# The low part of w and the products of Q's transform as VectorE operations of 1024 columns

### What is the reference?

```python
qf = jnp.fft.fft(q, axis=2)
kf = jnp.fft.fft(k, axis=2)
corr = jnp.fft.ifft(qf * jnp.conj(kf), axis=2).real
topk = int(C * np.log(L))                      # 9
w, idx = jax.lax.top_k(corr.transpose(0, 1, 3, 2), topk)
w = jax.nn.softmax(w, axis=-1)
...
x = x + jnp.tanh(g_xattn[0]) * _L0_xattn_ref(_layernorm(x, axis=-1), ctx_4096, ctx_4096)
x = x + jnp.tanh(g_ffn[0]) * _L0_ffn_ref(_layernorm(x, axis=-1), ...)
```

### What does the change do?

`wt_low` is one operation of 1024 columns where it was two of 512, and waits for both halves of the high part. `products` is two operations of 1024 columns where it was four of 512. Both halves of `correlate` wait for both products. The counts of the semaphores stay the same.

```diff
-            def wt_low(b, h):
-                dve.wait_ge(wt_hi, 2 * b + h + 1)
-                nc.vector.tensor_tensor(wtl[:, cols(h)], ps_b[:, cols(h)], wth[:, cols(h)].bitcast(FP),
-                                        ALU.subtract).then_inc(wt_lo, 1)
+            def wt_low(b):
+                dve.wait_ge(wt_hi, 2 * (b + 1))
+                nc.vector.tensor_tensor(wtl[:, :], ps_b[:, :], wth[:, :].bitcast(FP),
+                                        ALU.subtract).then_inc(wt_lo, 2)
 
             def products(b):
                 dve.wait_ge(q_mm, b + 1)
@@
                 if over(b, 1):
                     dve.wait_ge(wt_mm, 2 * b)
-                for h in range(2):
-                    nc.vector.tensor_tensor(c1[:, cols(h)], ps_a[:, cols(h)], kc[:, cols(h)],
-                                            ALU.mult).then_inc(prod_ab, 1)
-                    nc.vector.tensor_tensor(c2[:, cols(h)], ps_a[:, cols(h)], ks[:, cols(h)],
-                                            ALU.mult).then_inc(prod_ab, 1)
+                nc.vector.tensor_tensor(c1[:, :], ps_a[:, :], kc[:, :], ALU.mult).then_inc(prod_ab, 2)
+                nc.vector.tensor_tensor(c2[:, :], ps_a[:, :], ks[:, :], ALU.mult).then_inc(prod_ab, 2)
@@
                 if has(b):
-                    wt_low(b, 0)
-                    wt_low(b, 1)
+                    wt_low(b)
                 if has(b + 1):
                     products(b + 1)
@@
             def correlate(b):
                 for h in range(2):
-                    pe.wait_ge(prod_ab, 4 * b + 2 * (h + 1))
+                    pe.wait_ge(prod_ab, 4 * (b + 1))
                     for g in blocks(h):
```

### Where does the old version spend its time?

The page is one execution under the profiler, slowest core; times in us unless marked ns, Lnnn a source line. Parts: engine busy times, 40 slices in busy tenths (PEclk is TensorE's granted clock), DMA queues, the critical chain, the costliest instruction groups (busy, mean ns, idle before and its releaser), DMA issues.

```text
span 1349.2 us, 23351 instructions
## 1 busy us (share of the span) xinstructions
PE 1250.0 (93%) x7360; PEld 1086.9 (81%) x7360; DVE 981.4 (73%) x2243; ACT 726.8 (54%) x1449; POOL 598.7 (44%) x583
## 2 busy tenths in 40 slices
PE   3589999999999999577999999999999999999975
PEld 2467888888888877466999999999899999999965
DVE  2788888888888886278686668667876776677642
ACT  5755565665565532066665556555655665565521
POOL 3555555555555533243444345434543454345310
PEclk8699999999999999789999999999999999999997
DMA  6322333332222220332021101110111111111000
GB/s 239 110 71 87 98 90 103 118 105 86 86 86 86 86 55 34 135 98 95 17 63 48 47 31 62 47 47 31 62 46 42 36 62 34 46 45 63 1 16 32
DMA packets 42683, 92.64 MB, mean 69 GB/s; under 512 B 4752, under 2 KB 22288, under 8 KB 42640
## 3 DMA queue, kind: packets, MB, share of 16 engines
q1 hardware_dynamic: 42640, 92.11, 21.4%
HBM read 62.67 MB, written 16.78 MB: 59 GB/s over the span
## 4 chain that ended last, share of the span: by engine, by line
PE 40%; DVE 10%; issue 5%; ACT 2%; POOL 0%; DVEq 0%; DMA 0%; POOLq 0%; ACTq 0%
PE ps_t L1548 6%; PE ps_f L83 6%; PE ps_f L85 6%; PE ps_f L84 6%; PE ps_o L83 3%; PE ps_o L85 3%; PE ps_o L84 3%; DVE neg_row_max L1369 3%; PE ps_s L83 3%; PE ps_s L84 3%; PE ps_s L85 2%; DVE probs_t_lo L1383 2%; DVE bn L1335 1%; DVE x L1391 1%; DVE y_t_lo L1396 1%
## 5 line engine op out<-in xcount | busy, mean ns | idle before, releaser
L1142 POOL TENSOR_SCALAR probs<-probs,row_inv,tanh_gates 128x1024 f32<-128x1024 f32 x128 | 154.2, 1204 | 230.8 <-DVE row_inv L1376 224.9
L1230 ACT ACTIVATE probs_t_hi<-ps_t 128x512 fp32r<-128x512 f32 x256 | 138.8, 595 | 116.5 <-PE ps_t L1548 116.4
L1369 DVE TENSOR_REDUCE neg_row_max<-ps_s 128x1 f32<-128x1024 f32 x128 | 155.4, 1214 | 61.9 <-PE ps_s L85 61.7
L1221 ACT ACTIVATE probs<-ps_s,neg_row_max 128x1024 f32<-128x1024 f32 x128 | 143.5, 1121 | 61.2 <-DVE neg_row_max L1369 61.2
L1383 DVE TENSOR_TENSOR probs_t_lo<-ps_t,probs_t_hi 128x512 fp32r<-128x512 f32 x256 | 163.8, 681 | 9.8 <-ACT probs_t_hi L1230 9.7
L83 PE MATMUL ps_o<-probs_t_hi,v_t_lo 128*128 128x256 f32 x512 | 152.7, 298 | 5.7 <-DVE x L1391 5.7
L1548 PEld LDWEIGHTS ps_t<-ident,probs 128*128 128x128 f32 x1024 | 117.8, 141 | 42.2 <-POOL probs L1142 14.6
L1548 PE MATMUL ps_t<-ident,probs 128*128 128x128 f32 x1024 | 139.0, 277 | 13.5 <-DVE probs_t_lo L1383 5.8
L84 PE MATMUL ps_o<-probs_t_lo,v_t_hi 128*128 128x256 f32 x512 | 145.3, 284 | 0.0
L85 PE MATMUL ps_o<-probs_t_hi,v_t_hi 128*128 128x256 f32 x512 | 145.2, 284 | 0.0
L83 PE MATMUL ps_f<-a_w_hi,y_t_lo 128*128 128x384 f32 x384 | 134.4, 350 | 3.8 <-ACT ps_f L1264 1.7
(11 more groups left out here) (208 smaller groups left out, 3206.5 us busy)
## 6 DMA issues: line engine op xcount, KB each, us to landing
x_ln<-in_x SPq DMA_DIRECT2D x16, 512.0 KB, 3.3
ctx<-in_ctx SPq DMA_DIRECT2D x16, 512.0 KB, 4.2
x_res<-in_x SPq DMA_DIRECT2D x16, 512.0 KB, 4.4
x_dram<-x SPq DMA_DIRECT2D x16, 512.0 KB, 2.9
x2in<-x_dram SPq DMA_DIRECT2D x16, 512.0 KB, 3.2
ctx_stage<-in_ctx SPq DMA_DIRECT2D x16, 512.0 KB, 4.3
ctx_stage<-in_ctx_t SPq DMA_DIRECT2D x16, 512.0 KB, 3.7
out<-z SPq DMA_DIRECT2D x16, 512.0 KB, 2.7
```

The lines of the kernel that those rows point to most:

```text
L1142: nc.gpsimd.tensor_scalar(pr[n % 2][:, :], pr[n % 2][:, :], rinv[:, n:n + 1], tg[:, 0:1], ALU.mult, ALU.mult).then_inc(prob_r, 1)
L1221: nc.scalar.activation(pr[n % 2][:, :], ps_s[n % 2][:, :], ACT.Exp, bias=nmx[:, n:n + 1], accum_out=rsum[:, n:n + 1]).then_inc(exp_r, 1)
L1230: nc.scalar.activation(pth[g % 2][:, 4 * h:4 * h + 4, (n % GT) * P:(n % GT + 1) * P], ps_t[h][:, :].rearrange("p (k t) -> p k t", t=P), AC ...
L1369: nc.vector.tensor_reduce(nmx[:, n:n + 1], ps_s[n % 2][:, :], AX.X, ALU.max, negate=True).then_inc(max_r, 1)
```

### What were the times without the change?

| | us |
|---|---|
| median of 3 runs | 1352.11 (1350.54 to 1353.51) |
| the profiled execution: its time | 1351.0 |
| the profiled execution: span of its trace | 1349.2 |
| TensorE busy, of the span | 1250.0 (93%) |
| VectorE busy | 981.4 (73%) |
| ScalarE busy | 726.8 (54%) |
| GpSimd busy | 598.7 (44%) |

### What was expected?

TensorE was taken as the limit, with its operands' arrival deciding: a 0.5 to 0.55 us correlation gap over 14 periods gives 7.4 us, plus some 0.7 us for first products and last batch, 8.1 us: 1360.2 us, range 1356.5 to 1363.

### What happened to the run time?

Slower: a run takes 1.7% more time than it did.

The changed kernel takes 1375.07 us (1374.49 to 1376.68), beside 1352.17 us for the kernel before: ratio 1.0168, 95% interval 1.0149 to 1.0187. It is slower by 22.9 us, nearly three times what was forecast (8.1 us).

The account below looks back on a forecast made before the run.

Parts of the forecast that it names:

- What bounds: First half, 150 to 470 us: TensorE is busy all 320 us at full clock; only when it gets operands counts.
- The gap at the correlation: First correlation matmul starts near 305.1 instead of 304.57: a gap of 0.5 to 0.55 us in each of 14 periods.
- the sum: Whole kernel: 7.4 us from 14 steady periods and some 0.7 us for first products and last batch, 8.1 us.
- The sizes of the wide operations: VectorE: an operation of 1024 columns takes about 1.21 us, with a distance of 1.13 between starts.
- Two other terms: VectorE's low part starts 0.46 us later; products end at 304.85, and TensorE's correlation can start near 305.1.
- The 0.7 us that the sum added for the first and last batches: Outside steady periods: first products, awaited whole by correlation, and the last batch's low part add some 0.7 us.
- The low part costs nothing: VectorE's low part of w is out by 302.6, before TensorE's spectrum needs it, and so costs nothing.
- VectorE's idle time: First half: VectorE has idle time, so what it saves in work is worth nothing by itself.
- the strongest way to no loss: Spectrum's matmuls end after 304.57, covering the second products' wait: 1351.5 us; chances: within 0.2% 0.07, faster 0.03.

### Why was the prediction wrong?

The main cause, stated outright: the low part of w, as one operation that waits for both halves of the high part, makes VectorE 0.4 to 0.5 us later, and so it misses the end of a GpSimd operation, behind which the first of three small router operations would have got through. The three now take 1.16, 1.21 and 2.43 us (0.36, 1.22 and 1.33 before), the weighted h (the feed-forward's low-rank values, multiplied by the router's weights) comes 2.3 us later, and TensorE stands still at its transposition in each of 13 steady periods. A delay of 0.47 us put on VectorE ahead of these operations, with nothing widened, made the old kernel take 1373.78 us (1353.15 us without it, timed beside it); the changed kernel takes 1375.07 us, and 1352.17 us before.

1. **What bounds.** It was said that TensorE is the limit, fully busy and at its full clock (2.4 GHz, granted 1.00), and that only the time at which it gets its operands counts. That was right. The step that failed is the next: it took the products, and with them the correlation, for the only operands that come late, and put the later low part of w at nothing. The weighted h, which TensorE needs 9 us after the correlation's start, was not followed: its lateness costs 1.2 us a period beyond the gap at the correlation.
2. **The gap at the correlation.** It was said that the correlation's first matmul starts 0.5 to 0.55 us late in each period; measured 0.42 us ahead of the first matmul and 0.10 behind it, which the sum did not have, and 0.53 us for the whole period of batch 14, where no low part of Q is computed and nothing is stretched. The sizes of the wide operations were right: 1.22 us for 1024 columns, 1.13 from start to start. Two other terms were off and partly cancel: the low part of w starts 0.56 us later, not 0.46, and TensorE starts 0.05 us behind the end of the last product (284.78 to 284.83), where the sum had about 0.25. So the agreement of 0.52 with the forecast is in part luck. The 0.7 us that the sum added for the first and last batches came from no row; measured were 0.59 us ahead of the first steady period and 0.1 us behind the period of batch 14.
3. **"The low part costs nothing".** This is where the number went. It is right for the spectrum of w, its reader: the low part is done at 282.51, and the first matmul that needs it starts at 283.25. But with the low part alone widened the kernel took 1374.35 us, all of the loss, with no gap at the correlation. With the products alone widened it took 1351.49 us, ratio 0.9996 (0.9984 to 1.0008).
4. **VectorE's idle time.** It was said that VectorE has idle time, and its delay was followed no further than the products. The largest idle stretch, 2.3 us a period, is ahead of the last step of the feed-forward. It lies behind the small router operations, so it can't help them. Ahead of them there are 0.20 us of idle time at the first product with the spectrum of w. The profile put them down to TensorE, but VectorE also waits there for the semaphore of its own last product, which lets it go on 0.20 us behind that product's end, so that time moves along with the delay.
5. **The durations of small operations.** The forecast didn't look at them. The trace of the kernel before had the sign: a product of 128 x 15 elements that lasts 1.22 us, where a maximum over 384 columns takes 0.55 us. That is no time of computing: in another period the same product takes 0.17 us. The three take 0.23, 0.17 and 0.28 us when GpSimd is silent. In the loop each ends 0.03 to 0.14 us behind the end of a GpSimd operation. The Trainium skill, in "SBUF — State Buffer", section "Who interferes with whom", states that VectorE shares a port pair with GpSimd as an exclusive lock, that a VectorE instruction with two inputs in SBUF contends with a GpSimd instruction that reads SBUF, and that whoever issues first holds the pair for its whole instruction while the other blocks. By that rule the wait ends with GpSimd's instruction, and the trace agrees: the product of 128 x 120 that starts at 291.94 ends at 294.37, behind GpSimd's operation from 291.84 to 294.23.
6. **The size of the loss.** It goes in a step, as far as the runs show: delays of the small operations of 0.41, 0.47 and 0.49 us cost 22.9, 20.6 and 21.3 us, each over the kernel before as timed beside it, and with none (the products alone wide) nothing was lost. That the step lies at 0.33 us, the distance to the end of the GpSimd operation, is an estimate from the trace; no delay between 0 and 0.41 us was run. Before, the weighted h was done 0.59 us before TensorE loaded it (281.89 against 282.48). The stretching adds 0.8 + 1.1 us and the later start 0.41 us: 2.3 us. Less 0.52 us by which TensorE itself was late, and less the 0.59 us, 1.2 us of standing still are left; together with the 0.52 us that is the 1.7 us by which a period grew. Thirteen such periods are 22.2 us. Because the weighted h's time is set by GpSimd's row, the gap at the correlation is hidden under it: the kernel with that gap (1375.07 us) and those without (1374.35 and 1373.78 us) took nearly the same time.
7. **The test from the other side.** With GpSimd's low part of Q split into two operations of 512 columns, the changed kernel fell to 1360.09 us, ratio 1.0054 (1.0036 to 1.0072) over the kernel before. There the product of 128 x 120 takes 1322 ns instead of 2430, and what is left, 7.1 us over the kernel before as timed beside it, is about the gap that was forecast. The same split changes nothing in the kernel before (1352.57 against 1353.04 us). That the remainder near the forecast's 8.1 us agrees with it doesn't save the forecast: for the kernel as changed, its sum was short by 15 us.

What was named as the strongest way to no loss, that the spectrum's matmuls cover the wait for the second products, did not occur: TensorE's start is 0.42 us late in the trace. It does hold where only the products are wide, since the last one is then done at 273.81 and the correlation starts at 273.94.

### What carries over to other kernels?

Before moving work on VectorE by a few tenths of a microsecond, look for its tiny operations with long durations and lay GpSimd's timeline beside them: where they end with GpSimd's operations, expect their time to go in steps, and ask how near the next step is (here 0.33 us). Follow the delay to every reader on the limiting engine, not only to the one that the change touches. A long GpSimd operation beside short VectorE operations on SBUF tensors is worth splitting: here that gave back 15 us of the changed kernel's 22.9, and neither cost nor gained anything where the two did not meet (1352.57 against 1353.04 us). Putting it where VectorE works on PSUM is another way, which no run here tried.

### What did the runs show of the hardware that had not been expected?

- A VectorE `tensor_scalar` on 128 x 15 elements took 0.23 us beside a silent GpSimd and 1.16 us behind the start of a GpSimd operation of 1.29 us; a `tensor_tensor` of two SBUF tensors of 128 x 120 took 0.28, 1.33 or 2.43 us, by what GpSimd ran (nothing, an operation of 1.30 us, one of 2.39 us).
- The stop ended between two GpSimd operations that follow each other without idle time (290.63 and 290.59 in the trace), and one VectorE operation got through at each such boundary; GpSimd's own durations hardly changed (2.38 to 2.44 us for 1024 columns).
- VectorE's operations with one input in PSUM, and its maxima, replacements and sums, were not stretched. The product from PSUM and an SBUF tensor took 0.68 us for 512 columns, the weighted h 0.29, the sum over 128 x 120 elements 0.28 and four maxima over 128 columns 0.86 to 0.87, whether GpSimd ran its operation of 2.44 us beside them (kernel before) or nothing (changed kernel). A replacement in 128 columns took 0.28 us beside a GpSimd operation (at 286.21 in the kernel before) and beside none (at 288.64).
